# Later constant loads, row loads spread over more units and token scatters at other steps in an attention and mixture-of-experts kernel

## The diff under test

The decay rows, 12 loads issued at the very start, are now issued once the second chunk of x is normalised. The eight small loads of mask and identity blocks move behind the stores of the first chunk and the late constants. The 12 row loads of quad `q + 2` are issued at units 0, 1, 3, 5, 7, 8, 10, 12, 14, 15, 17 and 19 of window `q` and no longer at units 0 to 11, with the stores of attention outputs between them. `AHEAD` falls from 14 to 10: four pieces of quad `q + 2` are no longer sent in window `q`, and the transposition of the maxima stands four items later in the list (after unit 29 and not after unit 25, as the list of items after each unit is unchanged). A tile's token rows are scattered at units 25, 27 and 29 (first expert) and at units 5, 6 and 8 of the next window (second expert), before at 2, 5, 10 and 17, 21, 27 of one window; the load of the next tiles' token rows follows the second scatter. The clearing of padding rows goes from unit 31 to 22.

```diff
@@ -102,7 +102,7 @@
 ITEMS_BEFORE_BATCH = (1, 1, 1, 1, 1, 1, 3, 0, 0)
 EVACUATE = (12, NU + 6)
 BATCH_OF = {g: b for b, groups in enumerate(BATCHES) for g in groups}
-BETWEEN_BATCHES = ((2, 5, 10), (17, 21, 27))
+BETWEEN_BATCHES = ((25, 27, 29), (NU + 5, NU + 6, NU + 8))
 COUNTS_STEP = 22
 MAXIMA_STEP = 26
 PIECE_BANKS, SCORE_BANKS = 4, 3
@@ -112,10 +112,10 @@
 SHARES_STEP = 27
 COUNTS_AT = 20
 ROUTE_FROM = 3
-AHEAD = 14
+AHEAD = 10
 AHEAD_OF_MAXIMA = 4
-PACE = 2
-STORE_BESIDE = 8
+STEPS_OF_LOADS = [7 * g // 4 for g in range(12)]
+STORE_BESIDE = (9, 4)
 NLOAD = 2 * SIDES_OF_ARRAY * len(K_PART)
 
 
@@ -142,7 +142,7 @@
 LAST_ITEM = PRO + 1 + WIN * (NQ - 2) + len(stream(1, more=1))
 MOVE_FROM = 2
 PADS_FROM = MOVE_FROM + 1
-PADS_STEP = 31
+PADS_STEP = 22
 
 SLOTS = (2 * B * T + E * (P - 1)) // P
 CH = 4
@@ -180,6 +180,7 @@
 assert DEEP == PAIRS
 AHEAD_OF_PRODUCT = 2
 EARLY_FREE = 6
+DECAYS_AFTER = 2
 
 
 def skewed(stages, begin):
@@ -476,6 +477,15 @@
             for c in range(CHUNKS):
                 sp.sem_inc(parts_out[c], 16 * 4)
                 sp.sem_inc(xn_out[c], 16)
+            def load_masks():
+                sp.wait_ge(masks_clear, 2)
+                for side in range(SIDES_OF_ARRAY):
+                    rows = slice(ROW_TILE * side + 1, ROW_TILE * (side + 1))
+                    sp.dma_start(key_mask[rows, :], mask_neg[0:HALF_P - 1, 0:HALF_P]).then_inc(consts_in, 16)
+                    sp.dma_start(query_mask[rows, :], mask_negT[1:HALF_P, 0:HALF_P]).then_inc(consts_in, 16)
+                    sp.dma_start(key_rows[rows, HALF_P:P], ident_b[0:HALF_P - 1, 0:HALF_P]).then_inc(consts_in, 16)
+                    sp.dma_start(query_rows[rows, HALF_P:P], ident_b[1:HALF_P, 0:HALF_P]).then_inc(consts_in, 16)
+
             def load_x_chunk(b, c):
                 sp.dma_start(xb[c], x_t[:, bass.ds(TB * b + CT * c, CT), :]).then_inc(x_in[c], 16)
 
@@ -530,14 +540,6 @@
             sp.wait_ge(xn_half, 1)
             load_x_chunk(1, 0)
             store_normalised(0, 0, 0)
-            sp.wait_ge(masks_clear, 2)
-            for side in range(SIDES_OF_ARRAY):
-                rows = slice(ROW_TILE * side + 1, ROW_TILE * (side + 1))
-                sp.dma_start(key_mask[rows, :], mask_neg[0:HALF_P - 1, 0:HALF_P]).then_inc(consts_in, 16)
-                sp.dma_start(query_mask[rows, :], mask_negT[1:HALF_P, 0:HALF_P]).then_inc(consts_in, 16)
-                sp.dma_start(key_rows[rows, HALF_P:P], ident_b[0:HALF_P - 1, 0:HALF_P]).then_inc(consts_in, 16)
-                sp.dma_start(query_rows[rows, HALF_P:P], ident_b[1:HALF_P, 0:HALF_P]).then_inc(consts_in, 16)
-
             def load_rows(q, n, g):
                 part, side, of_array = g // (2 * SIDES_OF_ARRAY), g // SIDES_OF_ARRAY % 2, g % SIDES_OF_ARRAY
                 aug, src, parts_ = ((k_aug, k_parts, K_PART), (q_aug, q_parts, Q_PART))[side]
@@ -602,17 +604,19 @@
                     if b == 0 and c == 0:
                         for name in LATE_CONSTS:
                             sp.dma_start(*loads[name]).then_inc(consts_in, 16)
+                        load_masks()
             for c in range(CHUNKS):
                 sp.wait_ge(parts_out[c], 16 * 4 * (B + 1))
 
             def window(q, n):
                 for g in range(NLOAD):
                     if 0 < q < NQ - 2:
-                        sp.wait_ge(s_done, NU * q + 1 + PACE * g // 2)
+                        sp.wait_ge(s_done, NU * q + 1 + STEPS_OF_LOADS[g])
                         load_rows(q + 2, (n + 2) % AUG, g)
-                    if g == STORE_BESIDE and q > 0:
+                    if g == STORE_BESIDE[1] and q > 0:
                         store_half(q - 1, 1)
-                store_half(q, 0)
+                    if g == STORE_BESIDE[0]:
+                        store_half(q, 0)
                 if q + 1 < NQ:
                     load_maxima(q + 1, (n + 1) % AUG)
 
@@ -715,13 +719,15 @@
                 nc.gpsimd.memset(query_mask[row, :], NEG).then_inc(masks_set, 1)
             pool.wait_ge(masks_set, 4 * SIDES_OF_ARRAY)
             for n in range(AUG):
+                nc.gpsimd.memset(v_q[n][:, :, :, HD:2 * HD], 1.0).then_inc(ones_set, 1)
+
+            pool.wait_ge(xn_ready, DECAYS_AFTER)
+            for n in range(AUG):
                 for side in range(SIDES_OF_ARRAY):
                     row = ROW_TILE * side + DATA_ROWS
                     pool.dma_start(k_aug[n][row:row + DECAY_ROWS, :, :], k_rows[:, 0:HP, :]).then_inc(decays_in, 16)
                     pool.dma_start(q_aug[n][row:row + DECAY_ROWS + NSPLIT, :, :], q_rows[:, 0:HP, :]
                                    ).then_inc(decays_in, 16)
-            for n in range(AUG):
-                nc.gpsimd.memset(v_q[n][:, :, :, HD:2 * HD], 1.0).then_inc(ones_set, 1)
 
             def take_v(q, n):
 
@@ -818,28 +824,34 @@
                 pool.wait_ge(xn_out[c], 16 * (B + 1))
             pool.wait_ge(rows_ready, 1)
             pool.wait_ge(xs_zero, 32)
-            for q in range(MOVE_FROM, FIRST_TAIL):
+            def scatter(q, k):
                 r = q - MOVE_FROM
                 first_tile, count = MOVES[r], MOVES[r + 1] - MOVES[r]
-                pool.dma_start(x_move[:, 0:count, 1:W], xn_t[:, first_tile:first_tile + count, :]).then_inc(x_moved, 16)
+                pool.wait_ge(scattered, 16 * (2 * first_tile + k * count))
+                nc.gpsimd.tensor_copy(x_move[:, 0:count, 0:1].bitcast(i32),
+                                      y_row[:, first_tile:first_tile + count, k:k + 1]).then_inc(rows_ready, 1)
+                pool.wait_ge(rows_ready, 2 * r + k + 2)
+                for s in range(count):
+                    pool.wait_ge(exp_done, NU * q + BETWEEN_BATCHES[k][s] + SCORE_BANKS + 1)
+                    nc.gpsimd.indirect_dma_start(
+                        out=xs_dram, in_=x_move[:, s, :], in_offset=None,
+                        out_offset=bass.IndirectOffsetOnAxis(ap=slot[:, first_tile + s, k:k + 1], axis=0)
+                        ).then_inc(scattered, 16)
+
+            for q in range(MOVE_FROM, NQ - 1):
+                r = q - MOVE_FROM
+                if q > MOVE_FROM and q <= FIRST_TAIL:
+                    scatter(q - 1, 1)
+                    pool.wait_ge(scattered, 16 * 2 * MOVES[r])
+                if q < FIRST_TAIL:
+                    first_tile, count = MOVES[r], MOVES[r + 1] - MOVES[r]
+                    pool.dma_start(x_move[:, 0:count, 1:W], xn_t[:, first_tile:first_tile + count, :]).then_inc(x_moved, 16)
                 next_v(q, q % AUG)
-                pool.wait_ge(x_moved, 16 * r + 16)
-                for k in range(2):
-                    pool.wait_ge(scattered, 16 * (2 * first_tile + k * count))
-                    nc.gpsimd.tensor_copy(x_move[:, 0:count, 0:1].bitcast(i32),
-                                          y_row[:, first_tile:first_tile + count, k:k + 1]).then_inc(rows_ready, 1)
-                    pool.wait_ge(rows_ready, 2 * r + k + 2)
-                    for s in range(count):
-                        pool.wait_ge(exp_done, NU * q + BETWEEN_BATCHES[k][s] + SCORE_BANKS + 1)
-                        nc.gpsimd.indirect_dma_start(
-                            out=xs_dram, in_=x_move[:, s, :], in_offset=None,
-                            out_offset=bass.IndirectOffsetOnAxis(ap=slot[:, first_tile + s, k:k + 1], axis=0)
-                            ).then_inc(scattered, 16)
                 if PADS_FROM <= q < PADS_FROM + E:
                     clear_pads(q - PADS_FROM, q)
-                pool.wait_ge(scattered, 16 * 2 * (first_tile + count))
-            for q in range(FIRST_TAIL, NQ - 1):
-                next_v(q, q % AUG)
+                if q < FIRST_TAIL:
+                    pool.wait_ge(x_moved, 16 * r + 16)
+                    scatter(q, 0)
             for n in range(A_PIECES):
                 normalise(0, n)
```

## What the kernel has to compute

```python
xn = layernorm(x)
K, Q, V = split_heads(xn @ w.T + bias)             # 4 batches x 16 heads, 1024 x 16
S = einsum('hid,hjd->hij', K, Q) * SCALE           # i: row of the softmax
S = where(i < j, -inf, S) - (i - j)
attn = softmax(S, -1) @ V
s = attn @ o_w.T + o_b
idx, score = top_k(softmax(xn @ gate_w), 2)        # 8 experts, each token goes to 2
y = sum(score * alpha * (gelu(xn @ fc1[e] + b1[e]) @ fc2[e] + b2[e]) for e in idx)
out = x + s * silu(y)
```

## The kernel as it stood

| | |
|---|---|
| time, median of 3 runs | 734.17 us (732.51 to 738.13) |
| profiled execution | 733.14 us, span 731.3 us |
| PE busy | 696.2 us, 95% |
| DVE / ACT / POOL busy | 526.0 / 495.7 / 213.9 us |
| chain that ended last | PE 84%, DVE 7%, DMA 5% |
| decay rows `aug<-in_q_rows`, `aug<-in_k_rows` | 6 loads of 88.0 KB and 6 of 72.0 KB, median 8.4 and 8.1 us to landing |
| row loads `aug<-k_parts`, `aug<-q_parts` | 96 each of 128.0 KB, median 5.2 and 5.3 us to landing |
| starts of neighbouring windows, same batch of each | 338.98, 363.99, 388.99, 413.95 us |

### Profiler output for the unedited kernel

One profiled execution on the slowest core, in us unless ns is written; L12 is line 12 of the kernel. 1 busy time (PEld: TensorE's weight loads), 2 busy tenths in 40 slices (PEclk: granted clock), 3 DMA queues, 4 the chain that ended last, 5 costly groups with the idle time before them and its releaser, 6 DMA issues.

```text
span 731.3 us, 17260 instructions
## 1 busy us (share of the span) xinstructions
PE 696.2 (95%) x5914; PEld 446.8 (61%) x5914; DVE 526.0 (72%) x1130; ACT 495.7 (68%) x1019; POOL 213.9 (29%) x300
## 2 busy tenths in 40 slices
PE   5799999999999999999999999999889999999976
PEld 2455455555656565555556555655349899999865
DVE  2444776899999998988988999997224554444298
ACT  1475553567778777787777787778776666666374
POOL 5000000126113333333333332100024756666300
PEclk8999999999999999999999999999999999999988
DMA  9699947407646865675586567520168777865397
GB/s 175 214 279 275 365 185 182 170 10 114 133 113 114 190 134 136 157 153 148 123 188 143 150 128 183 128 42 18 55 151 242 247 201 214 217 204 179 111 386 251
DMA packets 77207, 124.44 MB, mean 170 GB/s; under 512 B 14185, under 2 KB 47465, under 8 KB 77001
## 3 DMA queue, kind: packets, MB, share of 16 engines
q1 hardware_dynamic: 68368, 98.32, 52.9%
q0 software_dynamic: 8752, 25.02, 11.3%
HBM read 72.56 MB, written 49.72 MB: 167 GB/s over the span
## 4 chain that ended last, share of the span: by engine, by line
PE 84%; DVE 7%; DMA 5%; issue 1%; ACT 1%; SPq 1%; POOL 0%; POOLq 0%; DVEq 0%; ACTq 0%
PE ps L1521 19%; PE ps L1454 14%; PE ps L1505 12%; PE ps L1609 8%; PE ps L1631 8%; PE ps L1402 7%; PE ps L1443 7%; PE ps L1409 4%; DVE mxa L1059 2%; DMA arena<-in_x 2%; PE ps L1592 2%; DVE x_room L1368 1%; DVE arena L1363 1%; DMA arena<-xs_dram 1%; DVE arena L1353 1%
## 5 line engine op out<-in xcount | busy, mean ns | idle before, releaser
L1059 DVE TENSOR_REDUCE mxa<-ps 128x1 f32<-128x512 f32 (+3 forms) x608 | 358.3, 653 | 45.8 <-PE ps L1443 27.8
L930 ACT ACTIVATE arena<-ps 128x512 f32<-128x512 f32 x576 | 303.5, 603 | 83.7 <-PE ps L1505 43.8
L1454 PE MATMUL ps<-aug 57*128 57x512 f32 (+3 forms) x768 | 217.6, 400 | 3.1 <-DVE mxa L1059 1.0
L1505 PE MATMUL ps<-aug 59*128 59x512 f32 (+3 forms) x768 | 214.8, 398 | 0.5 <-ACT arena L930 0.5
L1521 PE MATMUL ps<-arena,v_q 128*32 128x512 f32 (+3 forms) x1536 | 154.5, 497 | 6.7 <-ACT arena L930 6.3
L1505 PEld LDWEIGHTS ps<-aug 59*128 59x128 f32 x768 | 109.4, 186 | 76.2 <-ACT arena L930 68.6
L1454 PEld LDWEIGHTS ps<-aug 57*128 57x128 f32 x768 | 108.9, 186 | 48.2 <-DVE mxa L1059 32.1
L851 POOL DMA_INDIRECT y_dram<-arena,y_row_of x71 | 69.4, 977 | 52.6 <-DVE y_row_of L1292 45.1
L1443 PE MATMUL ps<-key_mask,key_rows 64*128 64x64 bf16 (+2 forms) x704 | 78.8, 208 | 0.0
L834 POOL DMA_INDIRECT xs_dram<-arena,slot x64 | 62.8, 982 | 53.8 <-ACT arena L930 38.7
L1609 PE MATMUL ps<-arena 128*128 128x128 f32 x568 | 75.3, 276 | 0.0
(11 more groups left out here) (143 smaller groups left out, 664.9 us busy)
## 6 DMA issues: line engine op xcount, KB each, us to landing
aug<-k_parts SPq DMA_DIRECT2D x96, 128.0 KB, 5.2
aug<-q_parts SPq DMA_DIRECT2D x96, 128.0 KB, 5.3
arena<-xs_dram SPq DMA_DIRECT2D x71, 128.5 KB, 2.2
k_parts<-arena SPq DMA_DIRECT2D x16, 512.0 KB, 4.7
q_parts<-arena SPq DMA_DIRECT2D x16, 512.0 KB, 5.0
arena<-y_dram SPq DMA_DIRECT2D x16, 512.0 KB, 7.3
xn_dram<-arena SPq DMA_DIRECT2D x8, 512.0 KB, 7.7
a_dram<-arena SPq DMA_DIRECT2D x128, 32.0 KB
```

What stands on the lines that cost most here:

```text
L930: nc.scalar.activation(prob_slot(q, i), score_bank(q, i), ACT.Exp).then_inc(exp_done, 1)
L1059: nc.vector.tensor_reduce(dst, src, AX.X, ALU.max).then_inc(piece_used, 1)
L1454: ins = nc.tensor.matmul(banks[:, at_ * width:(at_ + 1) * width], k_aug[n][rows, hp, ib * P:(ib + 1) * P], q_aug[n][rows, hp, lo:lo + widt ...
L1505: ins = nc.tensor.matmul(out_[:, col0:col0 + hi - lo], q_aug[n][rows, h // SIDES_OF_ARRAY, jb * P:(jb + 1) * P], k_aug[n][rows, h // SIDES ...
```

## Measured

New time over old: 1.0522, so slower.

The changed kernel takes 773.79 us (median; 770.05 to 782.23) against 734.82 us of the kernel before, measured beside it: a ratio of 1.0522 (95% interval 1.0493 to 1.0551), 39 us slower. The profiled execution took 767.49 us, with a span of 765.5 us; it was the fastest of the changed kernel's executions, so its trace shows some 34 of the 39 us. The engines run as many instructions as before.

What follows compares the result with a forecast made beforehand. The prediction took TensorE to bound the kernel nearly everywhere. From 734.2 us it took 6 for the start and 1 for spreading row loads and scatters, and added 2 for later maxima: about 729 us, between 721 and 738.

Steps and rivals of the forecast that it cites:

- the term for the lower count: At the next window's first unit: maxima about 2 us later against about 1.5 us margin, costing about 2 us in all.
- stand beside it, off the path: Row loads and scatters in the windows: not bounding; spreading them wins back only the early windows' unevenness, 1 us.
- The way to the other side: Strongest case against: maxima, beside the scatters, 1 us late in each of 15 windows, 15 us against 7 gained, 742 us.
- The start: At the kernel's start: moving the decay loads away brings gate weights and the second chunk of x forward, 6 us gained.

## Afterwards

### Why the prediction was wrong

The prediction was 729 us: 6 us gained at the start, 1 us gained from a smoother middle, 2 us lost to later maxima. Measured were 773.79 us, 39 us slower than before. The main cause is the lower count of pieces sent ahead, `AHEAD` from 14 to 10 with the list of items after each unit unchanged: put into the kernel with the new start alone, it raised the time from 730.87 to 757.71 us. The second cause is the late row loads: put back to units 0 to 11 in the changed kernel, with the stores between them, they brought it from 773.79 to 757.12 us.

**The step that cost most: the term for the lower count, 2 us instead of 26.8 us.** The prediction priced it as late maxima only: 2 us later, against a margin of about 1.5 us, so "a few tenths in most windows" and 2 us in all. By its own numbers it should have been more, as 0.5 us in each of 15 windows are 7.5 us. The runs showed two effects. First, the late maxima. The margin was near: with the four DMAs alone held back by 1.9 us, TensorE stopped for a recorded 0.57 us in the window shown. But the stretch with the stop grew by 1.08 us, and the rest of the window kept its length; the late DMAs alone raised the time from 731.22 to 742.74 us, 11.5 us. Second, and without any term in the sum: lowering the count shifts every piece against the units, not just the maxima. VectorE is busy for 22.9 of 25.0 us in a window. In the trace of the new start with 10 pieces ahead, windows without any wait on a DMA took 26.10 us instead of 25.0, with VectorE's reductions back to back on the chain for some 7 us. Over about 14 windows this is 15 us, which is what remains of 26.8 after 11.5. That division rests on the traces and on the sum; how the pieces would fare at other units with timely maxima wasn't tried.

**The other step that failed: the row loads and scatters "stand beside it, off the path", with 1 us to win from spreading them.** That was read from a trace in which the last row load went out at unit 11 and the first piece that needs it came after unit 21. The change puts the last load at unit 19 and the piece after unit 25: the distance falls from 10 units to 6, about 4.2 us at 25.0 us for 36 units. A row load took a median of 5.2 us to land before, longer than that distance, and the sum held no term for it. In the changed kernel the last load landed 4.92 us after its issue in the window shown, and TensorE stopped for row loads 12 times, 10.2 us in all. Most of these stops went with the new place of the token-row load, 384 KB beside the last row loads: with scatters, token rows and the clearing of padding put back alone the waits fell to 3.3 us, 5 times, and the time to 760.08 us. That it was the token rows, and neither the scatters nor the padding, is read from the timeline; no run shows it. Where the row loads were early, the same move cost nothing (731.22 us with it, 730.87 without). So it was worth nothing or 14 us, by whether late row loads stood beside it.

**The way to the other side was named, but too small.** It had the maxima 1 us late in each of 15 windows, 742 us, which is near what the late DMAs alone gave (742.74 us). It was taken as the strongest case and was one of three causes; the shifted pieces and the late row loads came on top.

**The start was right in kind, 6 us forecast, 4 us measured.** The new start alone took 730.87 us against 735.03 us. The first projections and the second chunk of x came forward by 4.7 and 11.4 us, more than forecast. But the mask and identity blocks, put behind the first chunk's stores and the late constants, then landed at 37.8 us, after TensorE needed them for its third chunk: a new wait of 4.8 us, with the granted clock at 0.92 from 24.9 to 70 us instead of 0.97. The prediction had followed the loads that were moved out of the way, and not the new date by which they were needed.

### What to carry to other kernels

When a schedule parameter shifts a whole list, write down for each transfer when it is issued and when it is first needed, in the new schedule, and compare that distance with its landing time in the trace; "nobody waits for it" holds only for the old distances. Ask also which engine is nearly as full as the bounding one: here VectorE had 2.1 us to spare in 25, and moving its work within the window was enough to make TensorE wait for it, 1.1 us in each window. Price a stop by the starts of the same instructions on either side of it, in both kernels, and not by the recorded wait, which here showed about half. When a load moves later, look for who now waits for it, as the masks here.

### What the runs showed of the hardware

A load of only 8.0 KB had a landing time of 1.8 us at best, 2.1 us in the median and 3.5 us at worst in the changed kernel:

```profile
DMA to landing us min/median/max: 1.8/2.1/3.5
```

The Trainium skill, in "DMA: Bandwidth & Descriptors", section "Anatomy of one DMA — SWDGE (gpsimd) path", gives a fixed cost of about 2.0 us for each DMA on GpSimd's path; these go out from SyncE, and their median agrees. Ahead of the landing stand SyncE's issues, 2.42 us for four that go one after the other at 0.5 to 0.6 us each in the window shown: on the way of the maxima from one window to the next, the issuing took about as long as the landing.

A stop of 1.4 us for late maxima (the window of 29.59 us above) was followed by a lower granted clock of TensorE. The stretches around it, in the kernel with the new start and 10 pieces ahead:

```profile
291.00:294.00 3.00, 2.67 (x30) 1.35 (x26) 1.71 (x3) 1.38 (x3) 1.78 (x2) 1.00 0.45 125
294.00:297.00 3.00, 1.97 (x13) 1.20 (x13) 0.49 (x1) 0.90 (x2) 0.00 (x0) 0.72 0.97 267
297.00:300.00 3.00, 3.00 (x33) 1.59 (x30) 1.99 (x4) 1.06 (x2) 0.00 (x0) 0.71 0.60 93
300.00:303.00 3.00, 3.00 (x39) 2.18 (x38) 2.67 (x6) 2.82 (x7) 1.76 (x3) 1.00 0.96 164
```

The granted clock is 0.72 and 0.71 in the two middle stretches, so part of them ran at the lower of the two levels (1.2 and 2.4 GHz); from 300 us on it is full again. The batch of 16 value products in there took 1.77 us on the chain, and 1.00 us two windows earlier. That window lost 3.5 us against the two before it, of 26.10 us each, for a recorded stop of 1.4 us.
